# Linear attention with a decaying state, then an FP4 FFN: score blocks handled by pairs, and a new order of the attention steps on all engines

### What does this kernel compute?

```python
q, k, v = heads(Wq), heads(Wk), heads(Wv)          # 2 heads of 64
k = k / max(norm(k), 1e-12)
gamma = sigmoid(W_gamma * k + b_gamma)
lam = sigmoid(W_lambda * k + b_lambda)
rho = (1 - lam) * gamma
S = rho_t * S + (1 - rho_t) * outer(v_t, k_t)      # scan over the 256 tokens
y_t = q_t @ S
x = layernorm(x + y @ Wo.T)
h = silu(fp4_linear(x, w_gate)) * fp4_linear(x, w_up)   # 128 -> 352
x = layernorm(x + fp4_linear(h, w_down))                # both operands in FP4 blocks of 16
```

### What was edited?

The four score blocks move to banks 4 to 7, side by side, so that the two heads of one sequence can be masked by one VectorE instruction and copied by one ScalarE instruction; `ps_v` shares the last of them, bank 7, and u's transposes move to banks 2 and 3. The semaphores `scored`, `masked` and `crossed` are split by sequence. All four engines get a new order within a step, and the attention is one step deeper (`GROUPS + 4` steps instead of `GROUPS + 3`). The first FFN step goes from before step `GROUPS` to behind step `GROUPS + 2`. The computed values stay the same.

```diff
-        ps_k, ps_q, ps_v = ps[:, 0, :], ps[:, 1, :], ps[:, 2, :]
+        ps_k, ps_q, ps_v = ps[:, 0, :], ps[:, 1, :], ps[:, 7, :]
...
-        ps_a = [ps[:, b, 0:3 * P] for b in (5, 6, 7, 2)]
+        ps_a = ps[:, 4:8, 0:3 * P]
...
-            step2(0, 0, 0)
             step(GROUPS, 0, GROUPS // 2)
             step(GROUPS + 1, 1, GROUPS // 2)
+            step(GROUPS + 2, 0, GROUPS // 2 + 1)
+            step2(0, 0, 0)
             step2(1, 1, 0)
-            step(GROUPS + 2, 0, GROUPS // 2 + 1)
+            step(GROUPS + 3, 1, GROUPS // 2 + 1)
             ffn_steps(eng, step2, 2)
...
-            def cross(g, p, units):
-                for n in units:
-                    after(act, "masked", 4 * g + n + 1)
-                    nc.scalar.copy(a_sb[:, p, n, 1, :], ps_a[n][:, P:2 * P]).then_inc(S["crossed"], 1)
+            def cross(g, p, s):
+
+                after(act, ("masked0", "masked1")[s], g + 1)
+                after(act, "y_summed", g - 1)
+                nc.scalar.copy(a_sb[:, p, H * s:H * s + H, 1, :],
+                               ps_a[:, H * s:H * s + H, P:2 * P]).then_inc(S[("crossed0", "crossed1")[s]], 1)
...
-            def mask(g, p, units):
-                for n in units:
-                    after(dve, "scored", 4 * g + n + 1)
-                    pair = ps_a[n].rearrange("p (b t) -> p b t", b=3)[:, 0:3:2, :]
-                    v.tensor_tensor(a_sb[:, p, n, 0:3:2, :], pair, causal.unsqueeze(1).to_broadcast([P, 2, P]),
-                                    ALU.mult).then_inc(S["masked"], 1)
+            def mask(g, p, s):
+
+                after(dve, ("scored0", "scored1")[s], g + 1)
+                after(dve, "y_summed", g - 1)
+                pair = ps_a[:, H * s:H * s + H, :].rearrange("p n (b t) -> p n b t", b=3)[:, :, 0:3:2, :]
+                v.tensor_tensor(a_sb[:, p, H * s:H * s + H, 0:3:2, :], pair,
+                                causal.unsqueeze(1).unsqueeze(1).to_broadcast([P, H, 2, P]),
+                                ALU.mult).then_inc(S[("masked0", "masked1")[s]], 1)
```

More of the change, by code:

```diff
@@ L346, in scores @@
                     n, rows = H * s + hd, slice(DK * hd, DK * hd + DK)
-                    pe.matmul(ps_a[n][:, 2 * P:3 * P], v_sb[rows, p, s * T + P:(s + 1) * T],
-                              q_sb[rows, p, s * T + P:(s + 1) * T], start=True, stop=True).then_inc(S["scored"], 1)
+                    mm = pe.matmul(ps_a[:, n, 2 * P:3 * P], v_sb[rows, p, s * T + P:(s + 1) * T],
+                                   q_sb[rows, p, s * T + P:(s + 1) * T], start=True, stop=True)
+                mm.then_inc(S[("scored0", "scored1")[s]], 1)
             def step(j, p, i):
                 o = p ^ 1
[L352 to L355, removed]
+                if live(j, 3):
+                    g = j - 3
+                    after(pe, "u_moved", g + 1)
+                    for s in range(SEQ):
+                        after(pe, ("y_done", "res_done")[s], g)
+                        for b in range(3):
+                            mm = pe.transpose(ps_u[s][:, b * P:(b + 1) * P], u_sb[:, o, s, b, :], ident)
+                        mm.then_inc(S["u_turned"], 1)
+                if live(j, 1):
+                    g = j - 1
                     rhs = xT[:, bass.ds(g, 1), :].rearrange("p g t -> p (g t)")
-                    after(pe, "k_normed", g)
-                    pe.matmul(ps_k, wqkv[:, 1, :], rhs, start=True, stop=True).then_inc(S["k_proj"], 1)
+                    after(pe, "ss_logged", g + 1)
+                    pe.matmul(ps_q, wqkv[:, 0, :], rhs, start=True, stop=True).then_inc(S["q_proj"], 1)
                 if live(j, 2):
                     g = j - 2
+                    scores(g, p, 0)
+                if live(j, 3):
+                    g = j - 3
                     after(pe, "u_copied", 2 * (g + 1))
-                    after(pe, "crossed", 4 * (g + 1))
+                    after(pe, "crossed0", g + 1)
+                    after(pe, "crossed1", g + 1)
                     for s in range(SEQ):
@@ L371, in step @@
                                       start=True, stop=False, skip_group_check=True)
-                            mm = pe.matmul(ps_y[rows, s * T + P:(s + 1) * T], uT[:, p, s, 2, rows],
-                                           a_sb[:, p, n, 2, :], start=False, stop=True, skip_group_check=True)
+                            mm = pe.matmul(ps_y[rows, s * T + P:(s + 1) * T], uT[:, o, s, 2, rows],
+                                           a_sb[:, o, n, 2, :], start=False, stop=True, skip_group_check=True)
@@ L374, in step @@
                     mm.then_inc(S["y_summed"], 1)
+                if live(j, 0):
+                    g = j
+                    if isinstance(j, int) and j < 3:
+                        pe.wait_ge(S[("loaded_x0", "loaded_x1", "loaded_xr")[g]], 16)
+                    rhs = xT[:, bass.ds(g, 1), :].rearrange("p g t -> p (g t)")
+                    after(pe, "k_normed", g)
+                    pe.matmul(ps_k, wqkv[:, 1, :], rhs, start=True, stop=True).then_inc(S["k_proj"], 1)
+                if live(j, 3):
+                    g = j - 3
+                    if isinstance(j, int) and j == 3:
+                        pe.wait_ge(S["loaded_wo"], 16)
+                    after(pe, "y_done", g + 1)
+                    for t in range(GT):
+                        mm = pe.matmul(ps_o[:, t * P:(t + 1) * P], yT[:, o, t * P:(t + 1) * P], wo[:, :],
+                                       start=True, stop=True, skip_group_check=True)
+                    mm.then_inc(S["o_proj"], 1)
@@ L375, in step @@
                 if live(j, 1):
-                    scores(j - 1, o, 0)
+                    g = j - 1
+                    rhs = xT[:, bass.ds(g, 1), :].rearrange("p g t -> p (g t)")
+                    after(pe, "crossed1", g)
+                    pe.matmul(ps_v, wqkv[:, 2, :], rhs, start=True, stop=True).then_inc(S["v_proj"], 1)
                 if live(j, 0):
@@ L381, in step @@
                     pe.matmul(ps_ss, head_ones, k_sq[:, :], start=True, stop=True).then_inc(S["k_summed"], 1)
[L382 to L390, removed]
-                if live(j, 1):
[L392 to L405, removed]
+                if live(j, 1):
+                    g = j - 1
+                    scores(g, o, 1)
                 if isinstance(j, int) and j == GROUPS:
@@ L415, in step @@
                     mm.then_inc(S["w_turned"], 1)
[L416 to L422, removed]
+                if isinstance(j, int) and j == GROUPS + 1:
+                    pe.wait_ge(S["crossed1"], GROUPS)
                     wq_cols = w_q[:, :, :].rearrange("p c k -> p (c k)")
                     for c, (at, rows) in enumerate(CH):
-                        mm = pe.transpose(ps[0:rows, 5, c * P:(c + 1) * P],
+                        mm = pe.transpose(ps[0:rows, 7, c * P:(c + 1) * P],
                                           wq_cols[:, 6 * P + at:6 * P + at + rows], ident)
@@ L531, in _ @@
             act.wait_ge(S["setup"], 1)
-            def cross(g, p, units):
-                for n in units:
-                    after(act, "masked", 4 * g + n + 1)
-                    nc.scalar.copy(a_sb[:, p, n, 1, :], ps_a[n][:, P:2 * P]).then_inc(S["crossed"], 1)
+            def cross(g, p, s):
[3 more added lines that the diff above has]
+                               ps_a[:, H * s:H * s + H, P:2 * P]).then_inc(S[("crossed0", "crossed1")[s]], 1)
             def step(j, p, i):
                 o = p ^ 1
+                if live(j, 3):
+                    g = j - 3
+                    after(act, "y_done", g - 1)
+                    nc.scalar.activation(cols(fall, o), cent[:, :], ACT.Exp, scale=-1.0,
+                                         bias=zero[:, 0:1]).then_inc(S["fall_done"], 1)
+                    after(act, "y_summed", g - 1)
+                    for s in range(SEQ):
+                        after(act, "u_turned", 2 * g + s + 1)
+                        nc.scalar.copy(uT[:, o, s].rearrange("p b t -> p (b t)"), ps_u[s]).then_inc(S["u_copied"], 1)
+                if live(j, 2):
+                    g = j - 2
+                    after(act, "inv_logged", g + 1)
+                    after(act, "written", g)
+                    nc.scalar.activation(rho[:, :], log_inv[:, :], ACT.Exp, scale=-1.0,
+                                         bias=zero[:, 0:1]).then_inc(S["rho_done"], 1)
+                    cross(g, p, 1)
                 if live(j, 1):
                     g = j - 1
+                    after(act, "q_proj", g + 1)
+                    after(act, "scored0", g - 1)
+                    after(act, "scored1", g - 1)
+                    nc.scalar.copy(cols(q_sb, o), ps_q).then_inc(S["q_copied"], 1)
                     after(act, "k_normed", g + 1)
@@ L550, in step @@
                     g = j - 2
[L551 to L558, removed]
+                    after(act, "centred", g + 1)
+                    after(act, "u_grown", g)
```

(98 more changed lines are left out.)

111 lines of the change are left out of this document (34 added, 77 removed).

### What did one profiled run look like?

How to read it: one execution, slowest core, us unless ns; L and a number is a source line. 1 busy time by engine, 2 the same in 40 slices (tenths; PEclk the granted TensorE clock), 3 DMA queues, 4 the chain that set the end, 5 groups by cost and what they waited for, 6 DMA issues and landing times.

```text
span 245.5 us, 3885 instructions
## 1 busy us (share of the span) xinstructions
PE 183.7 (75%) x1019; PEld 125.7 (51%) x1019; DVE 190.7 (78%) x485; ACT 162.8 (66%) x366; POOL 112.0 (46%) x144
## 2 busy tenths in 40 slices
PE   1759779598988875797294978888888888847770
PEld 0225456455646554684142656665666666626660
DVE  1197898999999998946979698999999999985100
ACT  2346668576786974650444547888888899946673
POOL 0033436353141432231116556677777777746631
PEclk9995999979999999559768599999999999997797
DMA  6991000000000000000000000000000000000011
GB/s 192 312 294 49 0 4 1 0 0 3 0 1 0 0 0 0 3 1 0 0 0 3 0 3 0 21 21 24 23 19 9 15 21 21 21 21 23 21 45 52
DMA packets 7331, 7.52 MB, mean 31 GB/s; under 512 B 592, under 2 KB 5904, under 8 KB 7184
## 3 DMA queue, kind: packets, MB, share of 16 engines
q1 hardware_dynamic: 7312, 7.29, 9.7%
HBM read 5.20 MB, written 2.10 MB: 30 GB/s over the span
## 4 chain that ended last, share of the span: by engine, by line
PE 45%; DVE 19%; ACT 14%; issue 14%; POOL 3%; DMA 1%; SPq 0%; ACTq 0%; DVEq 0%; POOLq 0%
PE ps L492 10%; PE ps L465 7%; PE ps L456 4%; PE ps L381 3%; PE ps L495 3%; PE ps L451 3%; PE ps L396 2%; ACT h_step L634 2%; PE ps L446 2%; ACT hqT L643 2%; PE ps L343 2%; DVE cum L794 2%; ACT ss_log L585 2%; PE ps L388 2%; DVE v_sb L780 2%
## 5 line engine op out<-in xcount | busy, mean ns | idle before, releaser
L1046 POOL TENSOR_TENSOR h_round<-h_magic,h_sum 128x704 f32<-128x704 f32 x16 | 26.8, 1676 | 20.6 <-DVE h_sum L897 20.6
L492 PE MATMUL ps<-wdT,hqT 128*128 128x130 f32 (+1 forms) x192 | 30.0, 294 | 6.8 <-ACT hqT L648 6.8
L492 PEld LDWEIGHTS ps<-wdT,hqT 128*128 128x128 f32 (+1 forms) x192 | 25.4, 200 | 9.8 <-ACT hqT L648 9.4
L1011 POOL TENSOR_TENSOR u_sb<-wr,grow 128x256 f32<-128x256 f32 x16 | 11.3, 728 | 37.3 <-DVE wr L811 29.6
L456 PE MATMUL ps<-wuT,xqT 128*128 128x352 f32 x64 | 26.0, 499 | 0.0
L465 PE MATMUL ps<-wgT,xqT 128*128 128x352 f32 x64 | 24.5, 509 | 2.0 <-ACT xqT L612 2.0
L1050 POOL TENSOR_TENSOR b_q<-h_round,block_scale 128x704 f32<-128x704 f32 x16 | 22.2, 1388 | 1.9 <-POOL h_round L1046 1.3
L446 PE MATMUL ps<-consts,b_q 128*128 128x128 f32 x32 | 7.4, 315 | 19.5 <-ACT hqT L643 12.2
L343 PE MATMUL ps<-q_sb,v_sb 64*128 64x256 f32 x64 | 13.7, 498 | 10.3 <-DVE v_sb L780 10.3
L624 ACT ACTIVATE x_step<-x_norm 128x256 bf16<-128x256 f32 x16 | 6.7, 418 | 21.1 <-DVE x_norm L930 21.1
L1055 POOL TENSOR_TENSOR b_q<-x_round,block_scale 128x256 f32<-128x256 f32 x16 | 10.1, 631 | 22.1 <-DVE x_round L940 22.1
(11 more groups left out here) (138 smaller groups left out, 534.6 us busy)
## 6 DMA issues: line engine op xcount, KB each, us to landing
out<-y_out SPq DMA_DIRECT2D x16, 128.0 KB, 1.8
xT<-x_by_feature SPq DMA_DIRECT2D x1, 1536.0 KB, 8.0
xT<-x_by_feature SPq DMA_DIRECT2D x2, 256.0 KB, 3.4
wqkv<-w_qkv SPq DMA_DIRECT2D x1, 192.0 KB, 2.3
consts<-const SPq DMA_DIRECT2D x1, 192.0 KB, 3.1
w_raw<-w_down SPq DMA_DIRECT2D x1, 176.0 KB, 4.1
w_raw<-w_gate SPq DMA_DIRECT2D x1, 128.0 KB, 3.2
w_raw<-w_up SPq DMA_DIRECT2D x1, 128.0 KB, 3.1
```

What stands on the lines that cost most here:

```text
L492: pe.matmul(ps_dn[:, t, :], hqT[0:rows, p, t, c, :], wdT[0:rows, c, :], start=(c == 0), stop=False, skip_group_check=True)
L1046: gp.tensor_tensor(h_round[:, :], h_magic[:, :, :].rearrange("p t f -> p (t f)"), h_sum[:, :, :].rearrange("p t f -> p (t f)"), ALU.subtra ...
```

### How fast was the old version?

| | |
|---|---|
| median of three runs | 247.54 us (245.27 to 248.14) |
| the profiled execution | 247.56 us, its span 245.5 us |
| TensorE busy | 183.7 us (75%) |
| VectorE busy | 190.7 us (78%) |
| ScalarE busy | 162.8 us (66%) |
| GpSimd busy | 112.0 us (46%) |

### What was expected?

VectorE was taken to set the pace in attention, with 9.90 us of work in a 10.66 us step. 247.5 - 4 (steps) - 4 (end of attention) + 2 (later FFN start) = 241.5 us, put at 242.0, range 236.0 to 249.0 us.

### What happened to the run time?

The edit cost 0.9% of the run time.

The changed kernel took 248.43 us, the median of 20 runs, and the kernel before 246.27 us in 20 runs beside them: a ratio of 1.009, 95% interval 1.006 to 1.012, so the change makes the kernel slower by about 2 us. A second set beside the experiments gave 248.40 us against 246.55 us, 1.006 (1.002 to 1.011).

The account below looks back on a forecast made before the run.

Parts of the forecast that it names:

- 0.6 us a steady step, 4 us over seven steps: Steady attention steps: wider masks save 0.1 to 0.3 us, a freed wait 0.42 us; 0.6 us a step, 4 us in all.
- The wait of 0.42 us ahead of kn: VectorE in a steady step waits 0.42 us for ScalarE's k_rn; the new orders can free it.
- 4 us from the end of attention: Last kn to outputs: VectorE idle times of 2.98 and 1.25 us and the moved FFN step (2.7 us) give 4 us.
- the extra unrolled step brings little work: Attention one step deeper: the additional unrolled step was said to bring little work; no size was given.
- 2 us for the late FFN start: Last residual to first hidden product takes about 9.8 us instead of 7.84 us, a cost of 2 us.
- The way that was named for the other side: New order waits on ScalarE or TensorE, step stays 10.6 us, drain 5 us longer: about 254 us; slower by over 2%: 0.15.
- the 8 us of gains: Two forecast gains together: 4 us from the steady steps and 4 us from the end of attention.

Follow-up runs that it names:

- the GpSimd move: Changed kernel with GpSimd's w_sum and w_rnd moved behind the u of steps 2 and 3: 244.34 us, 0.989 of the kernel before.
- both moves: Changed kernel with the first FFN step put earlier and GpSimd's w_sum and w_rnd moved behind u: 242.86 us, 0.985 of the kernel before.

### Why was the prediction wrong?

The forecast was 242.0 us, faster than before, with a range of 236 to 249 us. Measured were 248.43 us, 0.9% slower than before. The range holds the time, but the sign is wrong.

The main cause of the measured outcome is the filling of the pipeline, on GpSimd, to which the forecast gave no term: it counted one gain for every step, the first ones too. The new order does u one step later, and so put the first group's u behind a weight operation (w_sum) that waits for VectorE. GpSimd stood idle for 8.26 us, u started at 32.24 us, and all that hangs on it (transposes, scores times u, yT) came late: from the first to the fourth kn it took 36.11 us, no less than before (36.22 us). With two weight operations moved behind u, and nothing else, that stretch took 32.06 us and the changed kernel 244.34 us, 0.989 of before (0.982 to 0.997) instead of 1.006 to 1.009. The mean clock of the stretch was 0.89 then instead of 0.81, but 31.23 us at 1.00, in the kernel with one more move, leaves the clock less than 1 us. This one accident of order is worth 4.1 us, twice what the change lost. The second cost is the late start of the FFN. The kernel before, with the first FFN step moved late and nothing else, had its first hidden product 5.8 us later behind the last residual; its time was 1.008 of before (1.002 to 1.014), but 247.82 against 247.84 us by the medians of all runs, so in time this cost lies between nothing and about 2 us.

Point by point:

- **0.6 us a steady step, 4 us over seven steps: mis-sized, 2.4 us.** The three undisturbed steps went from 10.56 to 10.66 us to 10.17 to 10.32 us, about 0.4 us each. From the fourth to the eighth kn it is 2.3 us (44.22 to 41.94 us), from the first to the fourth 0.1 us. The wait of 0.42 us ahead of kn went, and the masks of a step got 0.34 us shorter (four of 417 ns to two of 666 ns; the forecast had 0.1 to 0.3 us). What was not seen: marks and one_plus now lie beside GpSimd's u and take 693 and 646 ns instead of 172 and 424 ns. Putting other work there gave marks its time back (160 ns) and left the step at 10.13 to 10.33 us, so that is not what bounds the step; what does stays open.
- **4 us from the end of attention: this step failed.** The forecast took them from idle times of VectorE between the last kn and the last residual, from the FFN step that leaves this stretch, and from less unrelated work ahead of the last kn; and it said that the extra unrolled step brings little work. From the last kn to the last residual nothing was won, 20.95 against 20.97 us, although the FFN step left: idle time fell from 5.9 to 3.4 us, but VectorE's work there rose from 15.06 to 17.57 us. The old order without the FFN step needs 17.57 us in all, with 12.82 us of VectorE work. So the new order, one step deeper, puts 4.75 us more VectorE work behind the last kn and takes 3.4 us longer (whether by its depth or by its sequence stays open); the forecast counted the work that leaves the stretch and not the work that the new order brings in. An earlier last kn is in the new order, but did not show: without the GpSimd wait it comes 73.16 us behind the first, 7.3 us less than the 80.44 us before, and in the kernel as it was changed it came 78.05 us behind, with 2.4 us left.
- **2 us for the late FFN start: right in kind, mis-sized.** The forecast put 9.8 us from the last residual to the first hidden product, where before it was 7.84 us; it was 13.7 us. The statistics of the eighth group, the layer norm of the seventh and the sums of w_down stand ahead of the first FFN step on VectorE (from 111.7 to 114.86 us), and TensorE, idle for 7.45 us, does the gate and up matmuls at 0.50 of its clock, 2.71 and 2.55 us instead of 1.45 and 1.35 us. With the first FFN step put earlier in the changed kernel the stretch was 7.85 us again; its time fell by 1.1 us over all ten runs, and by 1.5 us on top of the GpSimd move.
- **The sum.** Up to the last kn 2.4 us were won, in the drain (from there to the last residual) 0, at the FFN's start 5.9 us lost. The rest of the FFN was 2.7 us shorter, at a mean clock of 0.95 against 0.91, and the first kn came 0.5 us later. That is 1.3 us of loss between the spans of the two profiled runs, and 2 us by the medians. The profiled run of the kernel before (247.56 us) is 1.3 us above its median.
- **The way that was named for the other side** (the step stays at 10.6 us, the drain gets 5 us longer, 254 us) came in half: the step did get shorter, but the new order's drain is 3.4 us longer than the old one's without the FFN step.

That the time lies inside the range is luck: 2.4 us of the 8 us of gains came, and 5.9 us instead of 2 us were lost at the FFN's start. With both moves the changed kernel took 242.86 us (0.985, 0.977 to 0.993), near the 242.0 us that were forecast for it without them: 8.05 us were won up to the last kn and 2.86 us lost from there to the first hidden product, much like the forecast's 8 and 2 us, but not where it had put them.

### What carries over to other kernels?

When a software pipeline gets deeper, every piece of work that hangs on a fixed step number (weight preparation, the start of the next stage) must be placed again on every engine, since an in-order engine that waits for such a piece holds back all that stands behind it. Cost the filling, the draining and the start of the next stage by themselves, with the work that the extra depth brings into them: here the steady steps got 0.4 us shorter each, and one wait of 8.26 us in the filling cost 4.1 us. Count, too, the work that a longer drain holds: 17.57 us of VectorE work instead of 12.82 us here.

### What did the runs show of the hardware?

VectorE and GpSimd hold each other up when both work from SBUF, for whole instructions. Four scans of cum take 1.37 us alone and 4.70 us beside GpSimd's w_sum (29.61 to 32.27 us) and u; the subtraction for gap_tail, two elements a partition, takes 0.15 us alone and 2.11 us beside a weight operation; GpSimd's second u operation takes 0.61 us beside instructions of VectorE that read PSUM and 1.02 us beside inv_rho. The masks, res, kn and v_sb, which read PSUM, keep their 0.66 to 0.69 us. The Trainium skill, "SBUF — State Buffer", section "SBUF: two separate sides", says that the two engines share one pair of SBUF ports as an exclusive lock, taken by a VectorE instruction with two SBUF inputs or in a two-port mode, or by a GpSimd one, and that the loser waits for the whole instruction. The traces agree: the 0.15 us subtraction waited nearly as long as the weight operation ran (2.43 us).

TensorE's granted clock was at one of two levels, 0.50 (1.2 GHz) or 1.00 (2.4 GHz). It fell to 0.50 while TensorE stood idle: in the changed kernel for 7.45 us ahead of the FFN (0.50 from 114.4 to 124.6 us), in the kernel before for 4.10 us behind the first gate matmuls (119.9 to 126.7 us) and for 4.11 us in the drain of attention (99.4 to 109.7 us, with TensorE busy for 9.45 us of that). The time of a stretch goes with it. From the first hidden product to the end all kernels here do the same work (94.4 to 94.7 us of VectorE): the four traces with a mean clock of 0.94 or 0.95 there took 121.2 to 122.7 us, one at 0.93 took 122.9 us, and three at 0.91 or 0.92 took 124.0 to 124.7 us. The time of one and the same kernel mostly went with it too: with the FFN step early, a run at a mean clock of 0.948 took 242.52 us and one at 0.911 took 250.65 us, though one at 0.929 took 248.91 us.
